# Fetching x in four quarters and moving two weight loads to another queue, in a Mamba-and-MoE block on 8 cores

## The chip, the cores and the metric

The program runs on the 8 cores of one Trainium2 chip, one sequence to a core, with no traffic between the cores. The time is the device time of the slowest core in microseconds (us). Before the change it is 182.59 us, the median of 3 runs (182.45 to 182.88).

## What is computed

The layer is a state-space mixer followed by a mixture of experts, each with a layer norm ahead, a layer norm behind and a residual. The opening of the kernel, where the change sits, computes the first norm and the input projection:

```python
x = L0_attn_u                                  # (8, 512, 256), one sequence per core
h = (x - mean(x)) / sqrt(var(x) + 1e-5)        # layer norm over 256
zxbcdt = h @ W_in                              # W_in is 256 x 1156
z, xBC, dt = split(zxbcdt, [512, 512 + 640])
dt = softplus(dt + dt_bias)
xBC = silu(causal_dwconv(xBC, conv_w, conv_b)) # 4 taps
# chunked scan over xBC and dt, gate by silu(z), RMS norm, @ W_out
x = x + _layernorm(mixer(...))
x = x + _layernorm(moe(_layernorm(x)))         # 16 experts, top 4, and a shared one
```

## The kernel before

Each core holds its 512 tokens as four quarters of 128 tokens, one token to a partition; two quarters are a pair (`PAIR` = 2). Products run in split precision: every operand is kept as a rounded high part and a low part, and three products (high by high, low by high, high by low; lines 1084 to 1086) make one. So every weight part that arrives is first copied to its high part and then subtracted to give its low part.

The program is written by engine, each engine's instructions in a fixed order, with semaphores between them. In the opening:

- SyncE (line 299 on) issues loads from its queue: x in two transfers of a pair (line 305), `W_in` in four parts (line 307), in the order of `W_IN_PARTS`: part 0 is B, C and dt (132 columns), parts 1 and 2 are the two halves of x (256 columns each), part 3 is z (512 columns). Then come causal, w_o, the router weights and index (lines 308 to 311). Expert weights follow only when the low parts of all four weight parts are made (line 321).
- ScalarE's queue issues small and ident (lines 458, 459). ScalarE then loads its function table, computes a constant (lines 462, 464), and runs norm of quarters 0 and 1 (line 473), the high part of weight part 0 (line 469), the high part of the transposed first pair (line 477), norm of quarter 3, the high part of part 1, the high part of the second pair, the high part of part 2.
- VectorE (line 673 on) runs `in_stats(0)`: it waits for the first pair, runs two bn_stats (line 678) and two bn_aggr (line 683) and adds epsilon (line 686). `in_shift` (line 690) waits for GpSimd. `in_stats(1)` does the same for the second pair. Then it normalises quarter 2 (line 700), makes the low parts of the transposed x (line 694), and casts weight part 3 to its high part (line 706). Convolution taps (line 726) follow.
- GpSimd computes the inverse root by a power (line 374) for each pair, and then the low parts of the four weight parts in turn (line 369, `split_win`), each after that part's high part.
- TensorE runs 14 warm-up products (line 1098), waits for ident and for the normalised x, transposes (line 1093), runs three more warm-up products, and goes on to the projections (line 1126 for B and C, lines 1084 to 1086 for the rest), to the transposes of line 1201, and to the scan (lines 1219, 1239, 1267). The gated copies of the experts come last (line 619 makes a high part there).

Of the kernel before, what the change touches and what calls it, by code (L numbers as in the profile page):

```python
# [14 lines left out]
P = 128  # L15
KD = D_MODEL // P
QS = SEQ // P
# [10 lines left out]
W_IN_PARTS = [slice(2 * D_INNER, W_IN_COLS), slice(D_INNER, 3 * D_INNER // 2), slice(3 * D_INNER // 2, 2 * D_INNER), slice(0, D_INNER)]  # L28
# [41 lines left out]
def raw_parts(c):  # L70

    every = slice(0, P)
    if c != SHARED_CHUNKS - 1:
        return [(every, every, w_cols(c))]
    filled, down_cols = slice(P - LAST_ROWS, P), slice(D_OFF, D_OFF + D_MODEL)
    return [(rows, filled, down_cols) for rows in (slice(0, P - LAST_ROWS), filled)] + [(every, every, slice(G_OFF, U_OFF))]
# [30 lines left out]
def sandwich_kernel(nc, x, w_in, w_out, small_d, gates_w, moe_w, ident_d, causal_d, later_d, index_d, out):  # L107
# [6 lines left out]
    def sem(name):  # L114
        if name not in sems:
            sems[name] = whole.enter_context(nc.semaphore(name))
        return sems[name]

    def hold(engine):

        engine.sem_inc(sem("held"), 1)
# [4 lines left out]
    def alloc(name, shape, dt=F32):  # L126
        return whole.enter_context(nc.sbuf_tensor(name, shape, dt))
# [8 lines left out]
    def tokens(q):  # L136
        return slice(q * P, (q + 1) * P)
# [7 lines left out]
    def steps_of(i):  # L145
        return slice(i * PAIR, (i + 1) * PAIR)
# [5 lines left out]
    with whole:  # L152
# [19 lines left out]
        win_raw = alloc("win_raw", [P, KD, W_IN_COLS])  # L172
# [9 lines left out]
        x_in = alloc("x_in", [P, QS, D_MODEL])  # L182
# [102 lines left out]
        def expert_rows(r):  # L285

            first = r * P // I_MOE
            cut = min((first + 1) * I_MOE - r * P, P)
            parts = [(slice(0, cut), first)]
            return parts + ([(slice(cut, P), first + 1)] if cut < P else [])  # L290
# [3 lines left out]
        def spread_level(r):  # L294

            return 16 * sum(spread_parts[i] for i in range(r % SPREAD_SLOTS, r + 1, SPREAD_SLOTS) if i)

        with nc.Block() as block:
            @block.sync
            def _(sp):  # L300
                w_in_v = w_in.rearrange("(k p) n -> p k n", p=P)
                x_v = x.rearrange("(q p) d -> p q d", p=P)

                for i in range(2):
                    sp.dma_start(x_in[:, steps_of(i), :], x_v[:, steps_of(i), :]).then_inc(sem(f"x_loaded{i}"), 16)
                for i, cols in enumerate(W_IN_PARTS):
                    sp.dma_start(win_raw[:, :, cols], w_in_v[:, :, cols]).then_inc(sem(f"win_loaded{i}"), 16)
                sp.dma_start(causal[:], causal_d).then_inc(sem("causal_loaded"), 16)
                sp.dma_start(w_o[:], w_out.rearrange("(h p) n -> p h n", p=P)).then_inc(sem("wo_loaded"), 16)
                sp.dma_start(rw_raw[:], gates_w.rearrange("(k p) e -> p k e", p=P)).then_inc(sem("rw_loaded"), 16)  # L310
                sp.dma_start(index[:], index_d).then_inc(sem("index_loaded"), 16)

                def load_raw(c):

                    if c >= RAW_SLOTS:
                        sp.wait_ge(sem("w_lo_done"), c - RAW_SLOTS + 1)
                    for dst_rows, src_rows, cols in raw_parts(c):
                        sp.dma_start(raw[c % RAW_SLOTS][dst_rows, cols], moe_w[c, src_rows, cols]).then_inc(sem(f"raw_loaded{c % RAW_SLOTS}"), 16)


                sp.wait_ge(sem("win_lo_done"), len(W_IN_PARTS))
                for c in range(RAW_SLOTS):
                    load_raw(c)

                for c in range(RAW_SLOTS, W_SLOTS + RAW_SLOTS):
                    load_raw(c)
                sp.wait_ge(sem("comb_t_done"), 1)
                sp.dma_start(comb_dram, comb_t[:]).then_inc(sem("comb_stored"), 16)
                sp.wait_ge(sem("comb_stored"), 16)

                def load_spread(r):
                    if r >= SPREAD_SLOTS:

                        sp.wait_ge(sem("weighted_done"), r - SPREAD_SLOTS + 1)
                    for rows, e in expert_rows(r):
                        sp.dma_start(spread[r % SPREAD_SLOTS][rows, :], comb_dram[e:e + 1, :].to_broadcast(
                            [rows.stop - rows.start, SEQ])).then_inc(sem(f"spread_loaded{r % SPREAD_SLOTS}"), 16)

                for r in range(1, SPREAD_SLOTS):
                    load_spread(r)  # L340
                for r in range(ROUTED_CHUNKS):
                    if r >= SPREAD_SLOTS:
                        load_spread(r)
                    if W_SLOTS + RAW_SLOTS + r < CHUNKS:
                        load_raw(W_SLOTS + RAW_SLOTS + r)
                for q in LAST_ORDER:
                    sp.wait_ge(sem("final_done"), LAST_ORDER.index(q) + 1)
                    sp.dma_start(out[tokens(q), :], final[:, q, :]).then_inc(sem("out_stored"), 16)
                sp.wait_ge(sem("out_stored"), 16 * QS)
# [107 lines left out]
            def _(act):  # L457
                act.dma_start(small[:], small_d).then_inc(sem("small_loaded"), 16)
                act.dma_start(ident[:], ident_d).then_inc(sem("ident_loaded"), 16)
                nc.scalar.preload_act_table_set("natural_log_exp_and_others")  # L460
                act.wait_ge(sem("small_loaded"), 16)
                nc.scalar.activation(aneg[:], alog_row, ACT.Exp).then_inc(sem("a_exp_done"), 1)
# [210 lines left out]
            def _(dve):  # L673

                def in_stats(i):
                    dve.wait_ge(sem(f"x_loaded{i}"), 16)
                    for q in range(i * PAIR, (i + 1) * PAIR):
                        last = nc.vector.bn_stats(st0[:, q, :], x_in[:, q, :])
                    last.then_inc(sem("st0_done"), 1)
                    dve.wait_ge(sem("st0_done"), i + 1)  # L680
                    hold(dve)
                    for q in range(i * PAIR, (i + 1) * PAIR):
                        last = nc.vector.bn_aggr(mv0[:, q, :], st0[:, q, :])
                    last.then_inc(sem("mv0_done"), 1)
                    dve.wait_ge(sem("mv0_done"), i + 1)
                    nc.vector.tensor_scalar(ve0[:, steps_of(i)].unsqueeze(2), mv0[:, steps_of(i), 1:2], LN_EPS, None, ALU.add).then_inc(sem("ve0_done"), 1)
# [5 lines left out]
                def low_x(i):  # L692
                    dve.wait_ge(sem("xt_hi_done"), i + 1)
                    nc.vector.tensor_tensor(xt_lo[:, :, half_of(i)], p_xt_norm[i][:].rearrange("p (k n) -> p k n", k=KD), f32(xt_hi[:, :, half_of(i)]), ALU.subtract).then_inc(sem("xt_lo_done"), 1)

                in_stats(0)
                in_shift(0, slice(0, PAIR))
                in_stats(1)
                in_shift(1, slice(QS - 1, QS))
                nc.vector.tensor_scalar(x_norm[:, PAIR, :], x_in[:, PAIR, :], mv0[:, PAIR, 0:1], rs0[:, PAIR:PAIR + 1], ALU.subtract, ALU.mult).then_inc(sem(f"x_normed{PAIR}"), 1)  # L700
# [798 lines left out]
```

## Time and profile before

| | |
|---|---|
| median of 3 runs | 182.59 us |
| lowest, highest | 182.45, 182.88 us |
| profiled execution, its own time | 182.94 us |
| its span on the slowest core (core 4) | 181.2 us |
| spans of the eight cores | 180.1 to 181.2 us |
| TensorE, VectorE, ScalarE, GpSimd busy | 94%, 60%, 50%, 46% of the span |

The profile is one execution; times of instructions count from the start of each core's own span. In a row of the timeline stand the start, the time it took, the engine, the line, the operation, what it writes and reads, how many instructions are merged (x2) and, in brackets, the idle time before it with what ended it. A merged row's time runs from the first start to the last end. SPq and ACTq are the DMA issues of SyncE and ScalarE; a merged SPq row of x2 holds two issues.

### The profile page before, as it was taken

Reading aid. Unit: us, or ns where it says so; the run is one execution under the profiler, and the core shown is the slowest. Engines: PE = TensorE matmul, PEld = TensorE weight load, DVE = VectorE, ACT = ScalarE, POOL = GpSimd, SP = SyncE. Lnnn points to the kernel's source line nnn. Section 1 sums busy time; section 2 is a strip of 40 time slices with the busy share of each in tenths; the row PEclk is TensorE's granted clock in tenths of the full one; section 3 lists DMA queues with packets and bytes.
Section 4 is the critical chain, followed back from the end, with each engine's and each line's share of the span. In section 5 each row is a group of like instructions: output and inputs, shape, how many; then the busy total and the mean of one; then the engine's idle time right before and its main releaser. Section 6 shows DMA issues by size and latency. Waiting matters only on the chain.

```text
span 181.2 us, 2886 instructions; the slowest of 8 cores (180.1 to 181.2 us)
## 1 busy us (share of the span) xinstructions
PE 170.5 (94%) x1021; PEld 145.8 (80%) x1021; DVE 109.0 (60%) x247; ACT 90.8 (50%) x161; POOL 83.3 (46%) x77
## 2 busy tenths in 40 slices
PE   5899998998999999999999999999999999999970
PEld 4577677896789988988788888888888888888860
DVE  0569997678758469656357754554444554554473
ACT  3375999663733644583256454444444444443321
POOL 3295599746668400174255644444444444440011
PEclk9999999999999999999999999999999999999998
DMA  5880800002333310014758699677676797430003
GB/s 137 176 233 19 220 25 0 2 0 87 101 51 87 113 64 0 5 40 118 260 142 183 187 162 173 166 197 211 148 159 161 157 127 107 131 66 0 0 0 116
DMA packets 11215, 19.61 MB, mean 108 GB/s; under 512 B 1840, under 2 KB 4784, under 8 KB 11200
## 3 DMA queue, kind: packets, MB, share of 16 engines
q1 hardware_dynamic: 10768, 19.27, 44.9%
q10 hardware_dynamic: 432, 0.15, 0.4%
q8 instruction: 8, 0.13, 0.3%
q14 instruction: 7, 0.06, 0.1%
HBM read 18.86 MB, written 0.56 MB: 107 GB/s over the span
## 4 chain that ended last, share of the span: by engine, by line
PE 79%; DVE 6%; DMA 5%; ACT 3%; issue 2%; SPq 1%; POOLq 1%; DVEq 0%; POOL 0%
PE bank L1084 16%; PE bank L1086 15%; PE bank L1085 15%; PE bank L1377 6%; PE bank L1379 6%; PE bank L1378 6%; DMA win_raw<-in_W_in 5%; PE bank L1284 4%; PE bank L1224 2%; DVE conv L726 1%; PE bank L1239 1%; DVE win_hi L706 1%; PE bank L1267 1%; PE bank L1166 1%; PE bank L1219 1%
## 5 line engine op out<-in xcount | busy, mean ns | idle before, releaser
L401 POOL TENSOR_TENSOR w_lo<-win_raw,w_hi 128x768 fp32r<-128x768 f32 x15 | 27.7, 1848 | 35.6 <-ACT w_hi L558 35.0
L619 ACT ACTIVATE seg_hi<-bank 128x512 fp32r<-128x512 f32 (+2 forms) x34 | 17.8, 523 | 43.0 <-DVE bank L998 43.0
L401 POOL TENSOR_TENSOR win_lo<-win_raw,win_hi 128x768 fp32r<-128x768 f32 (+1 forms) x13 | 23.4, 1804 | 25.3 <-ACT win_hi L558 24.7
L1011 DVE TENSOR_TENSOR seg_lo<-bank,seg_hi 128x512 fp32r<-128x512 f32 (+1 forms) x32 | 19.4, 607 | 16.8 <-ACT seg_hi L619 16.5
L995 DVE TENSOR_TENSOR weighted<-bank,spread 128x512 f32<-128x512 f32 x22 | 15.2, 692 | 23.1 <-ACT bank L609 23.0
L1084 PE MATMUL bank<-xt_hi,win_hi 128*128 128x512 f32 (+1 forms) x76 | 28.1, 370 | 0.0
L1086 PE MATMUL bank<-xt_hi,win_lo 128*128 128x512 f32 (+1 forms) x76 | 27.8, 366 | 0.0
L1085 PE MATMUL bank<-xt_lo,win_hi 128*128 128x512 f32 (+1 forms) x76 | 27.6, 363 | 0.0
L1084 PE MATMUL bank<-xt_hi,w_hi 128*128 128x512 f32 (+1 forms) x72 | 26.2, 365 | 0.4 <-DVE xt_lo L882 0.4
L1085 PE MATMUL bank<-xt_lo,w_hi 128*128 128x512 f32 (+1 forms) x72 | 25.7, 357 | 0.0
L1086 PE MATMUL bank<-xt_hi,w_lo 128*128 128x512 f32 (+1 forms) x72 | 25.7, 357 | 0.0
L998 DVE TENSOR_TENSOR bank<-weighted,bank 128x512 f32<-128x512 f32 (+2 forms) x34 | 20.4, 601 | 6.1 <-ACT weighted L607 3.0
L609 ACT ACTIVATE bank<-bank 128x512 f32<-128x512 f32 x22 | 12.8, 584 | 12.1 <-PE bank L1086 12.1
L1377 PE MATMUL bank<-w_hi,seg_hi 128*128 128x256 f32 x60 | 17.0, 284 | 0.0
L1379 PE MATMUL bank<-w_hi,seg_lo 128*128 128x256 f32 x60 | 16.9, 281 | 0.0
L1378 PE MATMUL bank<-w_lo,seg_hi 128*128 128x256 f32 x60 | 16.8, 280 | 0.0
L1086 PEld LDWEIGHTS bank<-xt_hi,win_lo 128*128 128x128 f32 x76 | 14.3, 188 | 2.6
L1085 PEld LDWEIGHTS bank<-xt_lo,win_hi 128*128 128x128 f32 x76 | 14.3, 188 | 2.0
L1084 PEld LDWEIGHTS bank<-xt_hi,win_hi 128*128 128x128 f32 x76 | 14.3, 188 | 2.0
L1084 PEld LDWEIGHTS bank<-xt_hi,w_hi 128*128 128x128 f32 x72 | 13.6, 188 | 2.8 <-issue 0.9
L1086 PEld LDWEIGHTS bank<-xt_hi,w_lo 128*128 128x128 f32 x72 | 13.6, 188 | 2.1
L1085 PEld LDWEIGHTS bank<-xt_lo,w_hi 128*128 128x128 f32 x72 | 13.5, 188 | 1.6
(198 smaller groups left out, 345.9 us busy)
## 6 DMA issues: line engine op xcount, KB each, us to landing
win_raw<-in_moe SPq DMA_DIRECT2D x27, 384.0 KB, 4.4
spread<-comb_scratch SPq DMA_DIRECT2D x7, 256.0 KB, 7.7
spread<-comb_scratch SPq DMA_DIRECT2D x4, 224.0 KB, 4.4
spread<-comb_scratch SPq DMA_DIRECT2D x4, 192.0 KB, 6.3
spread<-comb_scratch SPq DMA_DIRECT2D x4, 160.0 KB, 5.1
x_in<-in_x SPq DMA_DIRECT2D x2, 256.0 KB, 4.3
win_raw<-in_W_in SPq DMA_DIRECT2D x2, 256.0 KB, 7.6
win_raw<-in_W_in SPq DMA_DIRECT2D x1, 512.0 KB, 8.9
```

The lines of the kernel that those rows point to most:

```text
L401: nc.gpsimd.tensor_tensor(w_lo[slot_of(c)][:, w_cols(c)], raw[c % RAW_SLOTS][:, w_cols(c)], f32(w_hi[slot_of(c)][:, w_cols(c)]), ALU.subtr ...
L609: nc.scalar.activation(p_g[b][:], p_g[b][:], ACT.Silu).then_inc(sem("silu_g_done"), 1)
L619: nc.scalar.activation(h_hi[s % H_SLOTS][rows, cols], hidden_bank(s)[rows, cols], ACT.Copy).then_inc(sem("h_hi_done"), 1)
L995: nc.vector.tensor_tensor(weighted[b][:], p_g[b][:], spread[r % SPREAD_SLOTS][:], ALU.mult).then_inc(sem("weighted_done"), 1)
L998: nc.vector.tensor_tensor(hidden_bank(s)[rows, cols], weighted[b][rows, cols], hidden_bank(s)[rows, cols], ALU.mult).then_inc(sem("hidden_ ...
L1011: nc.vector.tensor_tensor(dst, hidden_bank(s)[rows, cols], f32(h_hi[s % H_SLOTS][rows, cols]), ALU.subtract).then_inc(sem("h_lo_done"), 1)
L1084: nc.tensor.matmul(dst, lh, rh, start=start, stop=False)
L1085: nc.tensor.matmul(dst, lh, rl, start=False, stop=False)
L1086: return nc.tensor.matmul(dst, ll, rh, start=False, stop=stop)
L1377: nc.tensor.matmul(dst, hh[:, tokens(q)], hi, start=(s == (0, EARLY)[q // PAIR] and q % PAIR == 0), stop=False, skip_group_check=True)
L1378: nc.tensor.matmul(dst, hh[:, tokens(q)], lo, start=False, stop=False, skip_group_check=True)
L1379: last = nc.tensor.matmul(dst, hl[:, tokens(q)], hi, start=False, stop=(s in (EARLY - 1, FIRST_ROUTED - 1, len(STEPS) - 1)), skip_group_ch ...
```

## The change

`x_in` is loaded in four transfers of one quarter each (128 KB), each with a semaphore of its own, in place of two of 256 KB. Weight parts 0 and 1 are issued by ScalarE's queue, behind small and ident and ahead of the table load, in place of SyncE's. SyncE goes on with parts 2 and 3. VectorE waits for each quarter ahead of that quarter's bn_stats, in place of one wait for the pair. No instruction of compute is added, taken away or moved in its engine's order.

```diff
--- before.py
+++ after.py
@@ -295,15 +295,16 @@
+        w_in_v = w_in.rearrange("(k p) n -> p k n", p=P)
+
         with nc.Block() as block:
             @block.sync
             def _(sp):
-                w_in_v = w_in.rearrange("(k p) n -> p k n", p=P)
                 x_v = x.rearrange("(q p) d -> p q d", p=P)
 
-                for i in range(2):
-                    sp.dma_start(x_in[:, steps_of(i), :], x_v[:, steps_of(i), :]).then_inc(sem(f"x_loaded{i}"), 16)
-                for i, cols in enumerate(W_IN_PARTS):
+                for q in range(QS):
+                    sp.dma_start(x_in[:, q, :], x_v[:, q, :]).then_inc(sem(f"x_loaded{q}"), 16)
+                for i, cols in list(enumerate(W_IN_PARTS))[2:]:
                     sp.dma_start(win_raw[:, :, cols], w_in_v[:, :, cols]).then_inc(sem(f"win_loaded{i}"), 16)
@@ -457,6 +458,8 @@
             def _(act):
                 act.dma_start(small[:], small_d).then_inc(sem("small_loaded"), 16)
                 act.dma_start(ident[:], ident_d).then_inc(sem("ident_loaded"), 16)
+                for i, cols in list(enumerate(W_IN_PARTS))[:2]:
+                    act.dma_start(win_raw[:, :, cols], w_in_v[:, :, cols]).then_inc(sem(f"win_loaded{i}"), 16)
                 nc.scalar.preload_act_table_set("natural_log_exp_and_others")
@@ -673,8 +676,8 @@
                 def in_stats(i):
-                    dve.wait_ge(sem(f"x_loaded{i}"), 16)
                     for q in range(i * PAIR, (i + 1) * PAIR):
+                        dve.wait_ge(sem(f"x_loaded{q}"), 16)
                         last = nc.vector.bn_stats(st0[:, q, :], x_in[:, q, :])
```

## Rows read from the trace of the kernel before

**Rows 1.** The head of the page.

```profile
span 181.2 us, 2886 instructions; the slowest of 8 cores (180.1 to 181.2 us)
```

**Rows 2.** The page, chain that ended last, shares by engine.

```profile
PE 79%; DVE 6%; DMA 5%; ACT 3%; issue 2%; SPq 1%; POOLq 1%; DVEq 0%; POOL 0%
```

**Rows 3.** Timeline: first line 1239 on cores 6, 4, 7; last line 619 on 6, 4.

```profile
28.95 1.13 PE L1239 MATMUL bank<-mix,xs 128*128 128x128 f32 x8 [0.46 <-issue]
...
29.75 0.46 PE L1239 MATMUL bank<-mix,xs 128*128 128x128 f32 x2 [0.46 <-issue]
...
29.39 0.79 PE L1239 MATMUL bank<-mix,xs 128*128 128x128 f32 x5 [0.47 <-issue]
...
170.77 0.60 ACT L619 ACTIVATE seg_hi<-bank 128x512 fp32r<-128x512 f32 x1 [1.62 <-DVE bank L998]
...
171.59 0.60 ACT L619 ACTIVATE seg_hi<-bank 128x512 fp32r<-128x512 f32 x1 [1.62 <-DVE bank L998]
```

**Rows 4.** Chain in order of time (start, us, what), core 4.

```profile
3.28 8.91 DMA win_raw<-in_W_in
```

**Rows 5.** Timeline: line 706 on cores 4, 7, 0; line 369 on 4, 0.

```profile
12.21 1.84 DVE L706 CAST win_hi<-win_raw 128x1024 fp32r<-128x1024 f32 x1
...
12.05 0.69 DVE L706 CAST win_hi<-win_raw 128x1024 fp32r<-128x1024 f32 x1
...
12.37 1.47 DVE L706 CAST win_hi<-win_raw 128x1024 fp32r<-128x1024 f32 x1 [0.41 <-DMA win_raw<-in_W_in]
...
10.95 2.55 POOL L369 TENSOR_TENSOR win_lo<-win_raw,win_hi 128x512 fp32r<-128x512 f32 x2
...
10.74 2.55 POOL L369 TENSOR_TENSOR win_lo<-win_raw,win_hi 128x512 fp32r<-128x512 f32 x2
```

**Rows 6.** Timeline: statistics on cores 4, 0, 6; then core 4; one line's durations.

```profile
5.05 0.75 DVE L678 BATCH_NORM_STATS2 st<-x_in 128x6 f32<-128x256 f32 x2 [5.05 <-DMA x_in<-in_x]
...
4.84 0.75 DVE L678 BATCH_NORM_STATS2 st<-x_in 128x6 f32<-128x256 f32 x2 [4.84 <-DMA x_in<-in_x]
...
3.88 0.75 DVE L678 BATCH_NORM_STATS2 st<-x_in 128x6 f32<-128x256 f32 x2 [3.88 <-DMA x_in<-in_x]
...
7.36 0.75 DVE L678 BATCH_NORM_STATS2 st<-x_in 128x6 f32<-128x256 f32 x2
7.48 1.09 ACT L473 ACTIVATE x_norm<-x_in,shift,rs 128x256 f32<-128x256 f32 x2 [2.96 <-DVE shift L690]
...
2.23 5.25 PE L1098 MATMUL bank<-seg_hi,rows_r 128*128 128x512 f32 x14 [2.23 <-POOL rows_r L362]
...
L678 DVE BATCH_NORM_STATS2 st<-x_in x4: 410/416/427, 5.0 to 7.7; 128x6 f32<-128x256 f32 x4
```

**Rows 7.** Issues and ScalarE on core 4; landing of line 305, cores 4 and 3.

```profile
0.74 0.96 SPq L305 DMA_DIRECT2D x_in<-in_x  x2
1.75 2.00 SPq L307 DMA_DIRECT2D win_raw<-in_W_in  x4
...
4.30 2.74 SPq L309 DMA_DIRECT2D w_o<-in_W_out  x1
...
4.08 0.20 ACT L462 ACTIVATE aneg<-small 128x4 f32<-128x4 f32 x1 [1.12 <-DMA small<-in_small]
...
8.48 0.41 ACT L469 ACTIVATE win_hi<-win_raw 128x264 fp32r<-128x264 f32 x1
...
DMA to landing us min/median/max: 4.3/4.3/4.3
...
DMA to landing us min/median/max: 4.1/4.8/5.5
```

**Rows 8.** DMA queues (packets, MB, share of engines): 3 to 4 us, then 6 to 9.

```profile
q1 hardware_dynamic: 306, 0.30, 93.8%
q10 hardware_dynamic: 136, 0.06, 21.0%
...
q1 hardware_dynamic: 518, 0.59, 82.2%
```

## The prediction

> **What bounds the kernel now.** I read the page's head and its chain first, then that chain in order of time, then the first 30 us of the timeline on several cores, because eight cores that run one program are eight samples of the same opening. The profiled execution took 182.94 us on a span of 181.2 us [rows 1], so 1.7 us lie around the span; the median of the three runs is 182.59 us, 0.35 us under the profiled one. TensorE makes up 79% of the chain that ended last [rows 2]. A moved load can pay only where TensorE is late, in the opening.
>
> Does what happens in the opening reach the end? Core 6 starts its first scan products (line 1239) at 28.95 us, core 4 at 29.75 us, 0.80 us later. At their last split copy (line 619) they stand at 170.77 and 171.59 us, 0.82 us apart [rows 3]. So nothing behind the opening hides it: a gain or loss there is paid out at the end 1 for 1.
>
> What sets the opening? The chain in order of time names the last weight part: 8.91 us from its issue to 12.19 us [rows 4]. That is misleading. On core 4 VectorE takes up the cast of that part (line 706) at 12.21 us, but needs 1.84 us for it, against 0.69 us on core 7. On core 4 GpSimd's two splits (line 369) run from 10.95 to 13.50 us, and the cast ends at 14.05 us, 0.55 us behind them. On core 0 the splits end at 13.29 us and the cast, begun at 12.37, at 13.84 us: again 0.55 us behind [rows 5]. The cast waits for GpSimd's split, and that split hangs on another chain: x lands, statistics, power on GpSimd, shift, norm, transposes, copies, splits.
>
> On that chain core 0 begins its statistics at 4.84 us and core 4 at 5.05 us [rows 6]; the splits end 8.45 us later on both. Core 6, whose x landed at 3.88 us, is the said 0.80 us ahead for 1.17 us in x [rows 3, 6]. **So the landing of the first half of x sets the opening of the late cores**, and the last core sets the time. The profiled core, the slowest, is the one whose x came last.
>
> **The change, part by part.** (1) *The first half of x in two transfers.* Now VectorE waits for 256 KB and then runs two statistics, 0.75 us from the start of the first to the end of the second; one alone takes 0.41 us [rows 6]. If the first quarter lands at least 0.34 us before the second, its statistics are hidden, and the pair ends 0.41 us after the second quarter's landing, not 0.75. If that landing is where the pair's is now, the gain is 0.34 us. The second quarter is issued 0.50 us later, though (1.24 against 0.74 us [rows 7]: SyncE issues two in 0.96 us). The nearest row for the cost of this is the second pair, issued at 1.24 us in both kernels: on core 4 both pairs land 4.3 us after their issue, at 5.04 and 5.54 us [rows 7]. So the later issue costs from 0 (the quarter keeps the same place in the queue, as the second half of the first 256 KB) to 0.50 us. I take 0, because in the time from 3 to 4 us the engines, not the issues, set the pace: 0.36 MB in 1 us, with the queues' packets taking more than 100% of them [rows 8].
>
> Nothing behind takes the 0.34 us back. TensorE's 14 warm-up products end at 7.48 us (2.23 + 5.25), when ScalarE's first norm only starts; its result comes half of 1.09 us later [rows 6], so the transposes may move up by some 0.5 us before the warm-up would hold them.
>
> (2) *The second half in two transfers.* The quarters take 1.75 and 2.25 us, the places of the first two weight parts, so SyncE issues its last two parts when it does now: six issues stand ahead of the third load in either kernel [rows 7]. VectorE takes up quarter 2 now at 7.36 us, and would do so at 7.02 us, and quarter 3 at 7.36 us (now 7.36 + 0.34 = 7.70 us) [rows 6]. The second pair lands at 5.54 us on core 4 and at 6.74 us (1.24 + 5.5) on core 3, the latest that I found [rows 7]. The cover is 0.62 us on the worst core; cost 0 while it holds, 1 for 1 beyond.
>
> (3) *Two weight parts on ScalarE's queue.* They are issued behind the two small loads, each in about half a us. ScalarE's first activation runs at 4.08 us after 1.12 us of idleness, so the table load ends at 2.96 us [rows 7]; two issues later it ends at 3.9 us, still ahead of the landing of the data for that activation. The next work starts at 7.48 us [rows 6]. Cost 0; should an issue hold ScalarE as the load of w_o holds SyncE (2.74 us [rows 7]), the cover of 3 us between 4.5 and 7.48 us still takes it. Part 0 is taken up at 8.48 us with no wait before it [rows 7], so its earlier arrival buys nothing on core 4.
>
> (4) *Who shares the engines.* From 3 to 4 us both queues are at work, with 306 and 136 packets [rows 8]. Now the second queue runs dry after 64 KB of identity; with the change 388 KB of weights stand behind it, and from about 3.7 us on the rest of x has company. The first 256 KB of x has 256 packets, fewer than the 306 that pass from 3 to 4 us alone, so step 1 is barely touched; step 2 loses part of its cover. Its 256 packets would be joined by 114 at the ratio seen, 0.26 us at 442 packets per us. The upper bound takes one weight packet for each of x, at the pace of the weights alone from 6 to 9 us (518 packets in 3 us [rows 8]): 256 packets, 1.48 us. I take some 0.5 us, nearer to the first row, since that one has x in it; the cover of 0.62 us holds. From 6 to 9 us one queue takes 82% of the engines' time. Whether two would move more is open, from 0 to 18% of some 5 us, 0.9 us, for the last part; that alone buys nothing while its cast waits for GpSimd.
>
> A rule speaks against this step. The Trainium skill (DMA: Bandwidth & Descriptors, "Queues, rings and completion order") has each engine take turns between the queues that have work, packet by packet. The row shows fewer turns for the second queue (136 to 306), but that queue was empty for part of the time, so it neither bears out equal turns nor refutes them. By equal turns at 442 packets per us the second half of x comes 0.58 us later, just under the cover, and the sum would stay; the chance of the last rival would rise.
>
> The sum: 0.34 us less for the statistics, 0 for the rest: 182.59 - 0.34 = 182.25 us (the profiled execution would go from 182.94 to 182.60, its span from 181.2 to 180.9).
>
> **The rivals.** *A second prize: the cast gets ahead of the split.* On core 7 the cast began at 12.05 us and took 0.69 us, done before GpSimd's second split could delay it. Its line 1239 starts at 29.39 us, 0.36 us ahead of core 4, where x came last [rows 3, 5]. If the last part lands before GpSimd's second split begins, at some 11.9 us after the change (10.95 + half of 2.55 - 0.34), about 0.3 us come on top: 181.95 us. Core 7 had the part by 12.05 us, core 0 waited for it until 12.37 us [rows 5], so it needs 0.2 to 0.5 us of the 0.9 us in step 4. Against: no byte ahead of that part is gone. The Trainium skill (SBUF — State Buffer, "SBUF: two separate sides") describes the port pair that VectorE and GpSimd share as a lock which the first to start holds for its whole instruction; the 0.69 and 1.84 us agree.
>
> *No change.* The second quarter lands 0.3 to 0.5 us after the pair does now, through its later issue, through weights that take turns on an engine that is behind, or both quarters come at once when a stalled engine frees up, so that the split of the wait does nothing. The gain is eaten: 182.5 to 182.75 us. For it: core 4's two pairs landed just as far apart as they were issued. Against: the packets of the second quarter stand where they stood.
>
> *Slower: the fourth quarter becomes the gate.* Its place is VectorE's fourth statistics, at 7.70 us now. If the quarter lands later than that, the second shift, the norms, the splits and the cast all move with it. It decides from a landing 0.96 us behind the worst of now (6.74 us). At the upper bound of step 4 it lands at 6.74 + 1.48 = 8.22 us, 0.52 us of loss: 183.1 us. For it: the last of eight cores sets the time, and landings of x scatter by 1.17 us between cores already. Against: the middle value of step 4 leaves it harmless.
>
> **How the numbers follow.** Forecast 182.25 us (its own range 182.05 to 182.45) with 40%, the cast ahead 12%, no change 28%, the gate of the fourth quarter 20%. A measurement of this kernel can tell about 0.2% from no change, which is 0.37 us: faster begins below 182.22, slower above 182.96 us. The forecast sits at that border, so 24 of its 40 points, those in which a little of the second prize comes along, count as faster and 16 as same; with the 12 of the second prize and 2 from no change, faster is 0.38. Slower is the 20 of the gate and 2 from no change, 0.22. Same is 0.40. The range from 181.7 to 183.1 us takes in the second prize and the price of the slow case; it leaves out the half of that case that lies above 183.1 us, and little else.
>
> **What would show it.** Right: on the late cores the statistics start before 4.7 us and the second ends 0.41 us behind the wait for quarter 1; the first norm of the slowest core starts near 7.1 us, not 7.48; its line 1239 starts 0.3 us earlier. Second prize: a cast of 0.69 us on most cores. Wrong: VectorE idle for x ahead of its third or fourth statistics; a first norm at 7.3 to 7.5 us still; line 1239 later than 29.8 us. The forecast fails as a whole if the weights on the other queue delay the first 256 KB of x, which I hold to be moved before they start.

## The result, and the profile after

| | before | after |
|---|---|---|
| median | 182.55 us (182.45 to 182.88, 4 runs) | 184.0 us (183.8 to 184.29, 4 runs) |
| profiled execution: span of the slowest core | 181.2 us (core 4) | 182.2 us (core 3) |
| spans of the eight cores | 180.1 to 181.2 us | 180.4 to 182.2 us |
| latest start of the first scan products | 29.75 us (core 4) | 30.26 us (core 3) |

The change makes the kernel slower: ratio 1.0074, 95% interval 1.0055 to 1.0094. The forecast was 182.25 us, its range ended at 183.1 us, so both missed. The ratios here and below leave out three later executions of 201 to 202 us, in which the granted clock of one die went down to 0.82 (two of the kernel before, one of the control with a shorter warm-up).

The head of the page of after, and its chain by engine (as [rows 1, 2]):

```profile
span 182.2 us, 2888 instructions; the slowest of 8 cores (180.4 to 182.2 us)
...
PE 76%; DMA 7%; DVE 5%; issue 4%; ACT 3%; POOL 2%; POOLq 1%; DVEq 0%; SPq 0%; ACTq 0%
```

TensorE's share of the chain is 3 points lower, and DMA's 2 points higher. The chain in order of time says which DMAs (core 3: start, us, what):

```profile
1.18 3.64 DMA x_in<-in_x
...
6.72 2.86 issue
```

It begins with a quarter of x, where the chain of before named the last weight part [rows 4]. The line "6.72 2.86 issue" is a hole in which the profile shows no releaser, and it ends at GpSimd's second power: something that this power hangs on is late. The timeline of VectorE on core 3 shows what (line 681 is 678 of before, 709 is 706, 1242 is 1239):

```profile
3.50 0.43 DVE L681 BATCH_NORM_STATS2 st<-x_in 128x6 f32<-128x256 f32 x1 [3.50 <-DMA x_in<-in_x]
4.85 0.43 DVE L681 BATCH_NORM_STATS2 st<-x_in 128x6 f32<-128x256 f32 x1 [0.92 <-DMA x_in<-in_x]
6.90 0.43 DVE L681 BATCH_NORM_STATS2 st<-x_in 128x6 f32<-128x256 f32 x1
8.52 0.43 DVE L681 BATCH_NORM_STATS2 st<-x_in 128x6 f32<-128x256 f32 x1 [1.20 <-DMA x_in<-in_x]
12.91 0.71 DVE L709 CAST win_hi<-win_raw 128x1024 fp32r<-128x1024 f32 x1
30.26 1.13 PE L1242 MATMUL bank<-mix,xs 128*128 128x128 f32 x8 [0.47 <-issue]
```

The first two quarters come as step 1 wanted: the second begins at 4.85 us, and the shift behind it lets ScalarE's first norm start at 6.96 us, not 7.48 us as on core 4 of before [rows 6]. The fourth statistics, which ran from 7.70 us behind the third without a pause, now wait 1.20 us for the fourth quarter, until 8.52 us. It is so on all eight cores: the fourth statistics begin at 8.25, 7.84, 7.82, 8.52, 7.62, 8.03, 8.41 and 7.61 us, each behind a wait for x of 0.46 to 1.29 us. Before the change none waited there.

From there the time to the first scan products is fixed: 21.72 to 21.77 us on the six cores where the cast of line 709 takes 0.7 us, 22.05 us on the two (2 and 4) where it takes 1.8 us. Core 3: 8.52 + 21.74 = 30.26 us. Core 4 of before: 7.36 + 0.34 = 7.70 us for its fourth statistics, and 29.75 - 7.70 = 22.05 us with its cast of 1.84 us. **The fourth quarter of x is the gate of every core, and the slowest core starts its scan 0.51 us later.**

Who was in its way? The DMA queues of core 4 from 4 to 6 us (packets, MB, share of engines): of after,

```profile
q10 hardware_dynamic: 229, 0.13, 47.0%
q1 hardware_dynamic: 103, 0.09, 19.1%
```

Queue q1 is SyncE's, with x in it, and q10 ScalarE's, with the two weight parts. In these 2 us q10 moves 229 packets and q1 103, 2.2 to one. Before the change q1 moved 420 and q10 6. On the other seven cores q10 has 154 to 251 packets and q1 95 to 141, 1.6 to 2.1 to one.

The later scan is 0.51 of some 1.45 us. The rest is no loss of the opening on all cores, but of one core at a time: in each of the four runs of after one core is 0.6 to 1.1 us longer than the next. In the profiled run it is core 3. From its first scan products to its last split copy it takes 142.9 us, where all the others, before and after, take 141.8 us. The chain in order of time (first) and ScalarE's timeline (second) show one expert weight load that took 9.07 us:

```profile
81.43 9.07 DMA win_raw<-in_moe
```

```profile
90.53 0.85 ACT L561 ACTIVATE win_hi<-win_raw 128x768 fp32r<-128x768 f32 x1 [5.50 <-DMA win_raw<-in_moe]
```

ScalarE waits 5.50 us for it (at most 3.9 us for such a load in the profile of before), and TensorE 1.0 us. In two of the other runs the long core has a mean granted clock of 0.983 and 0.984, all the others 0.989 to 1.000; the experiments come back to that.

### The profile page after: what moved, and what is told of

Same layout as the page of the kernel before. It is cut to its first block, busy times and chain, and to the rows that moved or that the text cites. A ratio compares the mean times of both kernels' runs of the same rounds, so it can differ in the third digit from the quotient of the medians.

```text
span 182.2 us, 2888 instructions; the slowest of 8 cores (180.4 to 182.2 us)
## 1 busy us (share of the span) xinstructions
PE 171.3 (94%) x1021; PEld 146.6 (80%) x1021; DVE 108.1 (59%) x247; ACT 90.8 (50%) x161; POOL 83.7 (46%) x77
## 4 chain that ended last, share of the span: by engine, by line
PE 76%; DMA 7%; DVE 5%; issue 4%; ACT 3%; POOL 2%; POOLq 1%; DVEq 0%; SPq 0%; ACTq 0%
PE bank L1087 15%; PE bank L1089 14%; PE bank L1088 14%; PE bank L1380 6%; PE bank L1381 5%; PE bank L1382 5%; DMA win_raw<-in_moe 5%; PE bank L1287 4%; PE bank L1227 2%; DMA x_in<-in_x 2%; DVE bank L1001 1%; PE bank L1242 1%; PE bank L1270 1%; PE bank L1169 1%; PE bank L1222 1%
## 5 line engine op out<-in xcount | busy, mean ns | idle before, releaser
L1001 DVE TENSOR_TENSOR bank<-weighted,bank 128x512 f32<-128x512 f32 (+2 forms) x34 | 20.4, 601 | 6.0 <-ACT weighted L610 3.0
L612 ACT ACTIVATE bank<-bank 128x512 f32<-128x512 f32 x22 | 12.8, 584 | 11.8 <-PE bank L1089 11.7
L1087 PEld LDWEIGHTS bank<-xt_hi,w_hi 128*128 128x128 f32 x72 | 13.6, 188 | 2.8 <-issue 0.9
L1089 PEld LDWEIGHTS bank<-xt_hi,w_lo 128*128 128x128 f32 x72 | 13.6, 188 | 2.1
L1088 PEld LDWEIGHTS bank<-xt_lo,w_hi 128*128 128x128 f32 x72 | 13.6, 188 | 1.6
```

What stands on the lines that cost most here:

```text
L612: nc.scalar.activation(p_g[b][:], p_g[b][:], ACT.Silu).then_inc(sem("silu_g_done"), 1)
L1001: nc.vector.tensor_tensor(hidden_bank(s)[rows, cols], weighted[b][rows, cols], hidden_bank(s)[rows, cols], ALU.mult).then_inc(sem("hidden_ ...
L1087: nc.tensor.matmul(dst, lh, rh, start=start, stop=False)
L1088: nc.tensor.matmul(dst, lh, rl, start=False, stop=False)
L1089: return nc.tensor.matmul(dst, ll, rh, start=False, stop=stop)
```

## Experiments

The first four ran on a chip whose cores 4 to 7 show a clock of 0.98 in every run, also of the kernel before (183.17 us), so ratios are what compares there.

**Quarters of x alone.** All four weight parts back on SyncE's queue:

```diff
-                for i, cols in list(enumerate(W_IN_PARTS))[2:]:
+                for i, cols in enumerate(W_IN_PARTS):
@@ ScalarE
-                for i, cols in list(enumerate(W_IN_PARTS))[:2]:
-                    act.dma_start(win_raw[:, :, cols], ...)
```

> x in four quarters, all four weight parts back on SyncE's queue behind them. Theory S (the weights on ScalarE's queue take turns with the second half of x): the fourth quarter lands by 7.0 us on every core, VectorE's fourth statistics start by 7.2 us, and the time is 182.2 us, slightly under before (182.55). Rival I (the quarters themselves, smaller and the last one issued about 0.9 us later): the fourth statistics still start between 7.6 and 8.5 us and the time stays at 183.5 to 184.0 us.

Measured: ratio 0.9995 (0.9983 to 1.0007). The fourth statistics are at 6.0 to 7.4 us, on seven of the eight cores right behind the third (where the two follow each other, one row of x2 holds both). Core 4 is the one that waits (VectorE, then TensorE):

```profile
2.99 0.43 DVE L679 BATCH_NORM_STATS2 st<-x_in 128x6 f32<-128x256 f32 x1 [2.99 <-DMA x_in<-in_x]
3.76 0.43 DVE L679 BATCH_NORM_STATS2 st<-x_in 128x6 f32<-128x256 f32 x1 [0.34 <-DMA x_in<-in_x]
5.75 0.42 DVE L679 BATCH_NORM_STATS2 st<-x_in 128x6 f32<-128x256 f32 x1
6.79 0.43 DVE L679 BATCH_NORM_STATS2 st<-x_in 128x6 f32<-128x256 f32 x1 [0.63 <-DMA x_in<-in_x]
...
2.23 6.28 PE L1099 MATMUL bank<-seg_hi,rows_r 128*128 128x512 f32 x14 [2.23 <-POOL rows_r L363]
8.35 0.60 PE L1094 MATMUL bank<-ident,x_norm 128*128 128x128 f32 x4
```

So the loss isn't from the four transfers. Nor is there the gain of step 1, although both quarters are taken up by 3.76 us here, against 5.05 us for the pair in [rows 6]. The last two lines say why: TensorE's 14 warm-up products take 6.28 us on this core, and the transposes follow them without idle time. On the eight cores of this one run they take 4.88 to 6.28 us. I had read 5.25 us, from one core. On six of the eight cores the transposes stand right behind the warm-up (in the first profile of before on four).

Why the same 14 products differ can be read from TensorE's pace. Core 0 and core 4 of this run, busy times of PE, PEld, DVE, ACT and POOL with the number of instructions in brackets, granted clock, DMA share, GB/s:

```profile
6.00:7.00 1.00, 1.00 (x6) 0.69 (x5) 0.85 (x4) 0.84 (x2) 0.00 (x0) 1.00 0.71 177
...
6.00:7.00 1.00, 1.00 (x4) 0.80 (x3) 0.37 (x2) 0.95 (x2) 0.00 (x0) 1.00 1.00 182
```

On core 0 the products start 0.43 us apart until 5.25 us and 0.23 us apart from there; on core 4 they start 0.43 us apart to the end. The record of the granted clock begins at just these times, at 5.25 us on core 0 and at 8.30 us on core 4, and ahead of its first entry the rows print 1.00 for want of one. It is so on all cores of the two profiles of before, the two of after, and this one. Products of this size start 0.43 us apart too where the clock is recorded at 0.50 (core 5 of the control below). So the later the clock comes up, 5.2 to 8.4 us on these 40 cores, the longer the warm-up takes. That the clock stands at its lower level until then isn't recorded; it is concluded from the spacing.

**The weights alone.** x in two pairs, as before; parts 0 and 1 on ScalarE's queue, as after:

```diff
-                for q in range(QS):
-                    sp.dma_start(x_in[:, q, :], ...)
+                for i in range(2):
+                    sp.dma_start(x_in[:, steps_of(i), :], ...)
@@ VectorE, in_stats: again one wait for the pair
```

> x in two pairs as before, weight parts 0 and 1 on ScalarE's queue. Theory S: the second pair lands 0.6 to 1.5 us later than before, its statistics wait until 7.2 to 8.0 us on several cores, and the time is 183.0 to 183.8 us. Rival I: the second pair lands by 6.7 us as before and the time is 182.5 us.

Measured: ratio 1.0094 (1.007 to 1.0119), more than the whole change, but not as expected: theory S had a late second pair of x, rival I no loss. The pair isn't late, no core waits for it, and the fourth statistics start at 6.3 to 7.6 us. The weight parts are late. ScalarE on core 6:

```profile
8.86 0.43 ACT L472 ACTIVATE win_hi<-win_raw 128x264 fp32r<-128x264 f32 x1 [1.47 <-DMA win_raw<-in_W_in]
...
11.48 0.63 ACT L472 ACTIVATE win_hi<-win_raw 128x512 fp32r<-128x512 f32 x1 [1.21 <-DMA win_raw<-in_W_in]
```

Part 0 lands 7.2 us after its issue (5.6 to 7.2 us on the eight cores, 5.2 to 6.2 us before); on core 4 of before it was there ahead of its use at 8.48 us [rows 7]. Parts 2 and 3, which are needed last, have moved up in SyncE's queue, and share the engines with parts 0 and 1. One queue held all parts in the order in which they are needed; two queues hold no common order. The first scan products start at up to 30.76 us.

So the late x of after needs both halves of the change. The second pair is issued at 1.25 us here, ahead of the weights on the other queue (1.67 to 1.75 us). In after the third and fourth quarter are issued at 1.65 and 2.12 us, beside and behind weight part 0 (1.66 us).

**One part instead of two** (part 0 on ScalarE's queue, parts 1 to 3 on SyncE's, x in quarters):

```diff
-                for i, cols in list(enumerate(W_IN_PARTS))[:2]:
+                for i, cols in list(enumerate(W_IN_PARTS))[:1]:
```

> The changed kernel with only weight part 0 (132 KB) on ScalarE's queue, part 1 back on SyncE's. Theory S: a third of the sharing, so the fourth quarter lands between that of x4_only and that of the changed kernel, 7.2 to 7.6 us, time 182.6 to 183.3 us. Rival I: as the changed kernel, 183.5 to 184.0 us.

Measured: ratio 1.0013 (1.0001 to 1.0024). The fourth statistics lie at 6.8 to 7.95 us, between those of the quarters alone (to 7.4 us) and of after (7.61 to 8.52 us). The delay follows what stands in the second queue: none, 132 KB, 388 KB.

**Both queues for x.** Quarters 0 and 2 by SyncE, 1 and 3 by ScalarE, ahead of small and ident; all weights by SyncE:

```diff
-                for q in range(QS):
+                for q in (0, 2):
@@ ScalarE, ahead of small
+                for q in (1, 3):
+                    act.dma_start(x_in[:, q, :], ...)
```

> The version that both theories point to: x alone on both queues (quarters 0 and 2 on SyncE's, 1 and 3 on ScalarE's, ahead of small and ident), all weights on SyncE's queue behind x. Theory S: all of x is issued by 1.7 us, the fourth statistics wait for nothing, 181.9 to 182.2 us. Rival I: the smaller transfers cost as in x4_only, but the last one is issued 0.9 us earlier, so 182.5 to 183.0 us.

Measured: ratio 1.0033 (1.0017 to 1.0049), more than either theory expected. x is early, but what stood ahead is late. Core 2, TensorE and ScalarE:

```profile
9.03 0.66 PE L1095 MATMUL bank<-ident,x_norm 128*128 128x128 f32 x4 [0.79 <-DMA ident<-in_ident]
...
6.59 0.21 ACT L464 ACTIVATE aneg<-small 128x4 f32<-128x4 f32 x1 [2.66 <-DMA small<-in_small]
```

The first transposes wait for the identity now, 64 KB behind two quarters. Another gate has taken x's place.

**The two kernels again, on another chip.** No edit.

> The changed kernel once more. Two losses are to be told apart. The first is in every core: the fourth statistics wait for x until 7.6 to 8.5 us, and line 1242 starts 21.75 us (or 22.05 us, where the cast is behind the split) after them. The second was seen on one core only, which stood still for 1.1 us between 31 and 172 us behind a late load of expert weights. If the second belongs to the change, one core is again 0.6 to 1.1 us longer than the next in most runs, and the ratio is 1.007. If it was chance, the ratio is 1.003 to 1.005 and the longest core is within 0.3 us of the next.

> The kernel before, with a profile from this chip. Both theories: ratio 1.000. From the warm-up theory (the 14 warm-up products take 4.9 to 6.3 us by chance, and the first transposes stand behind them): on about half of the cores the first transposes follow the warm-up with no idle time.

Measured: after 183.09 us (182.88 to 183.76, 6 runs), ratio 1.0045 (1.0029 to 1.0062); before again, 1.0004 (0.9994 to 1.0014). In the profiles the latest first scan products start at 30.05 and 29.51 us, 0.54 us apart, as in the first pair of profiles (0.51 us). Only one of the six runs of after has a single long core (core 3, 181.9 us, clock 0.983, 1.1 us over the next). The gate is the stable part of the loss; the long cores come and go, and made the first measurement larger.

**A shorter warm-up**, to give the quarters room, and the same on the kernel before as its control:

```diff
-WARM_UP, FILL = 14, 3
+WARM_UP, FILL = 10, 3
```

> x in quarters, weights on SyncE's queue, and 10 warm-up products in place of 14. Theory W (the gain of the quarters is held back by the warm-up, which ends by 7.1 to 8.5 us): the first transposes now start at 6.7 to 7.9 us, when the normalised x is there, and the time is 0.3 to 0.5 us under x4_only, 0.3% under before. Rival (the opening is held by something else, or TensorE runs slower for want of the four products): no gain over x4_only, ratio 1.000 or above.

> The kernel before with 10 warm-up products. Theory W: there the last cores wait for x and not for the warm-up (first transposes at 8.0 to 8.3 us either way), so ratio 0.998 to 1.000. If the gain of x4_w10 comes from the shorter warm-up alone, this one shows the same gain.

Measured: quarters with 10 products 1.0003 (0.9986 to 1.0021), before with 10 products 1.002 (1.0006 to 1.0033). Of the 12 runs of the first, six lie at 181.93 to 182.14 us, under the median of before (182.4 us), whose own lowest is 182.12 us; the other six have one or more long cores. Six picked out of twelve are no gain. The control's profile shows one thing that makes a core long. Core 5, TensorE, and the same core by stretches (us, busy times of PE, PEld, DVE, ACT and POOL, granted clock, DMA share, GB/s):

```profile
2.23 3.91 PE L1098 MATMUL bank<-seg_hi,rows_r 128*128 128x512 f32 x10 [2.23 <-POOL rows_r L362]
8.17 1.09 PE L1093 MATMUL bank<-ident,x_norm 128*128 128x128 f32 x4 [2.03 <-ACT x_norm L473]
```

```profile
8.00:9.00 1.00, 0.83 (x5) 0.64 (x5) 0.46 (x4) 0.83 (x3) 0.28 (x1) 0.79 0.97 297
9.00:10.00 1.00, 1.00 (x5) 0.72 (x3) 0.55 (x3) 0.70 (x2) 0.73 (x2) 0.50 1.04 285
...
11.00:12.00 1.00, 1.00 (x6) 1.00 (x5) 0.00 (x0) 0.14 (x1) 1.00 (x1) 0.51 0.86 262
12.00:13.00 1.00, 1.00 (x11) 0.88 (x10) 0.51 (x1) 0.98 (x2) 0.26 (x1) 1.00 0.38 89
```

TensorE is idle for 2.03 us; behind it the granted clock stands at 0.50, the lower of its two levels, for some 3 us, in which it does 5 or 6 products per us, and then 11. Cores 1 and 5 show this, their first scan products start at 30.21 and 30.60 us, and their mean clocks are the lowest of the eight (0.986 and 0.984). So the warm-up isn't filler on the late cores, and a mean clock of 0.984 is the mark of one such stretch. It isn't the only thing that makes a core long: another execution of the control has a core 1.0 us over the next with a clock of 0.992.

**Quarters with 12 products**, the candidate to beat both (the edit as above, 12 for 10):

> Quarters of x, all weight parts on SyncE's queue, 12 warm-up products instead of 14. If it is the length of the warm-up that takes back what earlier x gives, TensorE's idle time before the first transposes stays under 0.6 us on most cores, the first window products of the slowest core start at 29.3 to 29.6 us, and the time is 0.1 to 0.3% under the kernel before (ratio 0.997 to 0.999). If the warm-up only hides what costs nothing further down (the cast and the statistics of the second half set the start), the ratio is that of the quarters alone, 1.000.

Measured: 182.06 us (181.88 to 182.92, 12 runs) beside 182.28 us, ratio 0.9993 (0.9981 to 1.0004). In its profile the latest first scan products start at 28.86 us, 0.65 us before those of the second profile of before (29.51 us), with no idle time over 0.47 us ahead of the first transposes; the two profiles come from two chips. The mean over all runs and cores of the spans falls by 0.19 us only. If there is a gain, it is under what these runs can tell from nothing.

**The weights later.** As after, but ScalarE issues parts 0 and 1 behind its first activations:

```diff
-                for i, cols in list(enumerate(W_IN_PARTS))[:2]:   # ahead of the table load
-                    act.dma_start(win_raw[:, :, cols], ...)
@@ behind the two aneg activations
+                for i, cols in list(enumerate(W_IN_PARTS))[:2]:
+                    act.dma_start(win_raw[:, :, cols], ...)
```

> As the kernel after, with the two weight parts issued by ScalarE some 2.7 us later, behind its first activations. If what delays the fourth quarter of x is that the weight parts are fetched at the same time, the fourth statistics come back to 5.6 to 7.2 us without a wait for x, and the weight parts now land late (after 9 us): the first window products go by the weights, and the time is 0.3 to 0.8% over the kernel before. If the cause lies in the four transfers on SyncE's queue themselves, the fourth statistics stay at 7.6 to 8.5 us as in the kernel after, with a wait for x of 0.5 to 1.3 us.

Measured: ratio 1.0216 (1.0196 to 1.0236). The fourth statistics are back at 6.1 to 7.4 us, on five cores with no wait for x. This is the run that tells the two causes apart: four transfers on SyncE's queue and two on ScalarE's, as in after, but not at the same time, and x isn't late. The expected slowdown was 0.3 to 0.8%; it is 2.2%. One part of that is that part 0 now lands 6.3 to 7.9 us after its late issue. Core 2, ScalarE, then TensorE:

```profile
6.16 1.10 ACT L476 ACTIVATE x_norm<-x_in,shift,rs 128x256 f32<-128x256 f32 x2 [1.83 <-DVE shift L693]
11.30 0.42 ACT L472 ACTIVATE win_hi<-win_raw 128x264 fp32r<-128x264 f32 x1 [4.05 <-DMA win_raw<-in_W_in]
...
33.33 1.13 PE L1242 MATMUL bank<-mix,xs 128*128 128x128 f32 x8 [0.44 <-issue]
```

The other part is the clock. TensorE idles for a copy of ScalarE's, which waits for part 0 (2.23 us on core 0, 2.66 us on core 5), and on seven of the eight cores, all but core 5, the granted clock then stands at 0.50 for some 3 us, from between 11.8 and 13.6 us. Core 0, then core 5:

```profile
12.46 0.84 PE L1096 MATMUL bank<-ident,x_norm 128*128 128x128 f32 x3
13.00:14.00 1.00, 1.00 (x7) 1.00 (x6) 0.00 (x0) 0.74 (x2) 0.63 (x1) 0.50 0.02 2
32.82 1.13 PE L1242 MATMUL bank<-mix,xs 128*128 128x128 f32 x8 [0.46 <-issue]
...
12.47 0.60 PE L1096 MATMUL bank<-ident,x_norm 128*128 128x128 f32 x4
13.00:14.00 1.00, 1.00 (x11) 0.86 (x10) 0.26 (x1) 1.00 (x3) 0.72 (x1) 1.00 0.00 0
31.63 1.13 PE L1242 MATMUL bank<-mix,xs 128*128 128x128 f32 x8 [0.46 <-issue]
```

Both start the second transposes at the same time, and the one with the lower clock starts its scan 1.19 us later. From the second transposes to the scan core 5 takes 19.2 us and the seven others 20.4 to 20.6 us, those with a short cast (0.7 to 0.8 us on cores 1, 3 and 6) too. That is near a third of the slowdown of 3.9 us.

**Other bytes on the second queue.** Quarters, all weight parts in order on SyncE's queue; causal and w_o, both needed much later, on ScalarE's:

```diff
-                sp.dma_start(causal[:], causal_d)...
-                sp.dma_start(w_o[:], w_out.rearrange("(h p) n -> p h n", p=P))...
@@ ScalarE, behind ident
+                act.dma_start(causal[:], causal_d)...
+                act.dma_start(w_o[:], w_out.rearrange("(h p) n -> p h n", p=P))...
```

> Quarters of x and all four weight parts in order on SyncE's queue; the causal mask and the output weights (w_o), which are needed much later, go to ScalarE's queue behind its two small loads. If any bytes on a second queue take their share from x while it lands, the fourth statistics are at 7.4 to 8.5 us with waits for x, and the time is 0.3 to 0.9% over the kernel before. If it matters only which weight parts stand in which queue, it is as the quarters alone: fourth statistics 5.6 to 7.1 us, ratio 1.000.

Measured: ratio 1.0146 (1.0126 to 1.0166). Six cores wait 0.47 to 0.92 us for the fourth quarter, until 7.06 to 7.69 us; and weight part 0, though it has its old place behind x, lands 7.1 to 8.7 us after its issue, against 4.3 to 5.0 us with the quarters alone. Core 7 from 5 to 6 us, queues of this kernel:

```profile
q10 hardware_dynamic: 235, 0.21, 65.8%
q1 hardware_dynamic: 112, 0.09, 33.3%
```

On the eight cores q10 has 1.2 to 2.1 packets for each of q1 in this stretch. So it isn't a matter of which weights: 576 KB that nobody waits for take more than half of the packets from those that the cores wait for. The expected upper end, 0.9%, was too low, since it counted late x and not the late weight part. On core 7, the slowest of the profile, the clock is also at 0.50 for some 3 us from 11.9 us on.

**Filling the hole.** As after, with two more warm-up products ahead of the second block of transposes (and GpSimd's wait on their count raised by one):

```diff
                 project_bc(0, win_hi, xt_hi, True, False)
+                keep_warm(2)
                 turn_input(1)
```

> The kernel after with two more warm-up products between the first and the second block of transposes, so that TensorE isn't idle while it waits for the second half of x. If part of the loss is the granted clock that falls behind that idle time on single cores, no core shows a mean clock under 0.99 or a span 0.6 us over the next one, the first window products still start 21.75 us behind the fourth statistics, and the ratio is 1.002 to 1.004. If the idle time has nothing to do with it, such cores appear as often as before (5 of 10 runs) and the ratio is 1.0045 or more.

Measured: 183.04 us (182.88 to 183.11, 6 runs), ratio 1.0037 (1.0023 to 1.0051). Core 5, VectorE and TensorE:

```profile
8.52 0.43 DVE L681 BATCH_NORM_STATS2 st<-x_in 128x6 f32<-128x256 f32 x1 [1.38 <-DMA x_in<-in_x]
...
30.25 1.13 PE L1243 MATMUL bank<-mix,xs 128*128 128x128 f32 x8 [0.47 <-issue]
```

The gate is untouched: 8.52 + 21.73 = 30.25 us. But no run has a core with a clock under 0.989 or over 0.3 us above the next, where the ten runs of after have five with such a gap of 0.6 us or more, three of them with a clock of 0.983 or 0.984. (Before has four such gaps in 56 executions on the two chips of these later runs, all with a clock of 0.991 to 0.994.) Six runs point to the idle time as the cause of those with the low clock; they are too few to prove it, and the interval overlaps that of after again.

## Why the prediction was wrong

*That the opening passes to the end 1 for 1* held: from the first scan products to the last split copy all cores take 141.8 us, in both kernels, save the one of the late expert load. What I hadn't looked at lies behind: from the start of the last split copy to the end of the span it is 9.0 to 9.6 us, though the last of the four stores of the output is issued 6.8 us behind it on all of them. The landing of that store scatters by 0.6 us, more than the whole forecast gain.

*Step 1, the first half, 0.34 us.* The mechanism was right, and the queue even kinder: with the quarters alone the second is taken up by 3.76 us on core 4. But "the transposes may move up by some 0.5 us before the warm-up would hold them" rested on 5.25 us of one core. The 14 products take 4.8 to 6.3 us, by when the clock comes up, and with the quarters alone it is mostly they that hold the transposes. The quarters alone gave 0.9995, not the forecast 0.998.

*Step 2, cover 0.62 us, cost 0.* It holds while the second queue is silent: with the quarters alone one core waits (0.63 us), with the weights issued later three (0.27 to 0.61 us). In after the cover was gone. The later issue that this step priced at nothing is also what puts the last two quarters beside the weights: x in pairs, with the same weights on the other queue, wasn't late.

*Step 3, the issues on ScalarE, cost 0.* Right: they end at 2.62 us, the table load at 3.94 us, and nothing on ScalarE waits for them.

*Step 4 is the one that failed*, by its size: "its 256 packets would be joined by 114 at the ratio seen, 0.26 us at 442 packets per us", and "I take some 0.5". On core 4 of after, from 4 to 6 us, x's queue is joined by 2.2 packets for each of its own, not 0.45 (1.6 to 2.2 on the eight cores), and the two together move 166 packets per us, not 442. I had taken both from the one stretch in which the second queue was running dry and the engines were at their fastest. On core 3 the last landing of x went from 6.74 us to 8.52 us, 1.78 us later, more even than the upper bound of 1.48 us; the quarters alone cost nothing there (their latest wait for x ends at 6.79 us). One for one, 0.58 us in the prediction, was nearer than the row that I preferred, and still too kind. What I called equal turns there was one row for one row. The Trainium skill (DMA: Bandwidth & Descriptors, "Queues, rings and completion order") has an engine drain a whole packet of typically 9 to 17 descriptors from one queue before it switches. The packets that the profile counts here are single rows of 528 bytes or 1 KB, so a count of two to one neither bears out nor refutes that rule.

*The rival "the fourth quarter becomes the gate"* is what happened, and its deciding point (7.70 us) was right. At 8.52 us it costs 0.82 us, and the second prize gives 0.30 us back on core 3, since its cast gets ahead of GpSimd's split (0.71 us): 0.52 us, measured 0.51. I gave it 20%, though "landings of x scatter by 1.17 us" and a cover of 0.62 us already said that the slowest core is the one without luck. By that alone the time would have been 183.1 us (182.55 + 0.51), the end of the range; the runs with the hole filled, 0.37% or 0.67 us over before, come near to it. The rest, some 0.15 us in the second measurement of after (183.09 - 182.4 - 0.54) and 0.94 us in the first (1.45 - 0.51), is single long cores, which no step had. Where the mean clock was 0.983 or 0.984, an idle TensorE ahead of the second transposes (up to 1.42 us in the profile of after) is the likely reason; it isn't shown, since no such execution of after was profiled, and it wasn't weighed. Whether the late expert load of the profiled run has to do with the change stays open; it was seen once.

What the weights on their own queue were worth at best, 0.9 us for the last part, came only as the 0.30 us of the cast, and with x in pairs they cost 0.9%, because part 0 was late. The forecast named neither: it asked when the moved parts arrive, and not what moves up behind them in the queue that they leave.

## What to carry to other kernels

One queue is an order; two queues are a race between orders. Before loads go to a second queue, list what is needed by when across both, and take for the share of the queue that matters what a stretch shows in which both are full; here five kernels that put late bytes beside early ones lost from 0.1 to 2.2%, the most where TensorE's clock fell as well. And before an opening is shortened, look at eight cores for what stands right behind it, here a warm-up whose length varies by more than the gain.

## What the runs showed of the hardware

- The same 14 products of TensorE at the start (512 columns each) took from 4.81 to 6.33 us, by core and run. They start 0.43 us apart until the record of the granted clock begins (5.1 to 8.4 us), and 0.23 us apart from there.
- Idle time alone doesn't settle whether the clock falls: with the weights later, core 0 idled 2.23 us ahead of its first projection and the clock fell to 0.50, core 5 idled 2.66 us and it stayed at 1.00. Between the two the first scan products start 1.19 us apart.
- With both queues full, the one that held the weight parts or w_o (256 to 512 rows of 528 bytes or 1 KB) got 1.2 to 2.2 packets for each one of SyncE's, and both together moved 166 packets per us from 4 to 6 us on core 4 where one queue alone moved 181 (quarters alone) and 210 (before). On all eight cores it is 125 to 194 per us with two queues and 166 to 224 with the quarters alone. A second queue brought no more packets, only others.
- A quarter of x (128 KB) landed first at 2.1 to 3.2 us behind its issue, the first pair (256 KB) at 2.8 to 4.4 us.
- The landing of the last store of the output varied by up to 0.6 us between the cores of one run.
